# An empty put, epsilon on VectorE, and two contexts moved into the rows' return

### What is the reference?

```python
def _layernorm(x, axis=-1, eps=1e-05):
    m = jnp.mean(x, axis=axis, keepdims=True)
    v = jnp.var(x, axis=axis, keepdims=True)
    return (x - m) / jnp.sqrt(v + eps)

def _moe_forward(x, gate_w, wi_gate, wi_up, wo):      # first layer: routed
    ...
    for k in range(TOP_K):
        ...
        pos_all = jnp.cumsum(onehot, axis=0) - 1
        pos = jnp.take_along_axis(pos_all, eid[:, None].astype(jnp.int32), axis=1)[:, 0]
        valid = pos < capacity
        disp = jnp.zeros((E, capacity, D), x_flat.dtype).at[eid, pos_c].add(jnp.where(valid[:, None], x_flat, 0.0))
        gate = jax.nn.silu(jnp.einsum('ecd,efd->ecf', disp, wi_gate))
        up = jnp.einsum('ecd,efd->ecf', disp, wi_up)
        expert_out = jnp.einsum('ecf,edf->ecd', gate * up, wo)
        tok_out = expert_out[eid, pos_c]
        out = out + jnp.where(valid[:, None], ew[:, None] * tok_out, 0.0)

def _L1_xattn_ref(query, key, value, Wq, bq, Wk, bk, Wv, bv):   # second attention
    q = jnp.einsum('bld,de->ble', query, Wq) + bq
    k = jnp.einsum('bld,de->ble', key, Wk) + bk
    v = jnp.einsum('bld,de->ble', value, Wv) + bv
    ...

x = x + jnp.tanh(g_xattn[0]) * _L0_xattn_ref(_layernorm(x, axis=-1), ctx_512, ...)
x = x + jnp.tanh(g_ffn[0]) * _L0_ffn_ref(_layernorm(x, axis=-1), ...)
x = x + jnp.tanh(g_xattn[1]) * _L1_xattn_ref(_layernorm(x, axis=-1), ctx_512, ctx_512, ...)
x = x + jnp.tanh(g_ffn[1]) * _L1_ffn_ref(_layernorm(x, axis=-1), ...)
```

### Which lines change?

An indirect put with all its targets out of bounds is issued by GpSimd ahead of the real ones, and the reads wait for one more put. Epsilon is added by VectorE behind the aggregation, instead of by GpSimd. The last two value contexts (j = 6 and 7) are computed and copied out in the rows' return, in place of four unread products there; four unread products are added ahead of the transposition of the first expert's rows.

```diff
@@ sync engine
-            sp.wait_ge(put_out, 16 * 2 * NT)
+            sp.wait_ge(put_out, 16 * (2 * NT + 1))
@@ GpSimd
                 pool.wait_ge(stats_in[i], end)
-                link(pool.tensor_scalar(ln_rstd[:, tiles], ln_mv[:, tiles, 1], EPS, None, ALU.add))
                 pool.tensor_tensor(ln_rstd[:, tiles], ln_rstd[:, tiles], half_neg[:, tiles],
                                    ALU.pow).then_inc(rstd_in[i], 1)
...
+            const(pool.iota(put_none[:, :], pattern=[[0, 1]], base=int(FAR), channel_multiplier=0))
...
             pool.wait_ge(zeroed, 16 * N_ZERO)
+            pool.wait_ge(h_in[1], 1)
+            put_rows(0, put_none[:, :])
             pool.wait_ge(put_in, 1)
@@ ScalarE
-            for j in range(2 * B):
+            def take_context(j):
...
+            for j in range(KV1_FIRST):
+                take_context(j)
             routed_experts()
...
             for e in range(E):
                 take_weights1(e)
+            for j in range(KV1_FIRST, 2 * B):
+                take_context(j)
             take_rows(0)
@@ VectorE
+            def padded_variance(i, first, end):
+                dve.tensor_scalar(ln_rstd[:, first:end], ln_mv[:, first:end, 1], EPS, None,
+                                  ALU.add).then_inc(stats_in[i], end - first)
...
                 for t in tiles:
-                    dve.bn_aggr(ln_mv[:, t, :], ln_stats[:, t, :]).then_inc(stats_in[i], 1)
+                    ins = dve.bn_aggr(ln_mv[:, t, :], ln_stats[:, t, :])
+                link(ins)
+                padded_variance(i, *groups_of(i)[s])
@@ TensorE
+                pe.wait_ge(put_in, 2)
+                for _ in range(4):
+                    pe.matmul(bank(7), ones_b[:, 0:P], ones_b[:, 0:BANK], start=True, stop=True)
                 transpose_rows(0)
...
                             if e == 0:
-                                pe.wait_ge(kv1_act, 2 * B - 2)
+                                pe.wait_ge(kv1_act, KV1_FIRST)
...
                         if i == 1:
                             pe.wait_ge(wt_in[0], 3 * E)
-                            pe.wait_ge(kv1_act, 2 * B)
...
-                if j >= 4:
+                if j >= KV1_FIRST:
+                    pe.wait_ge(wt_in[1], max(e for e in range(E) if W1_BANK[e] == KV1_BANK[j]) + 1)
+                elif j >= 4:
                     pe.wait_ge(kv1_act, j - 3)
...
-            for j in range(2 * B):
+            for j in range(KV1_FIRST):
                 context(j)
...
             for e in range(E):
                 turn_weights1(e)
-            unread(4)
+            for j in range(KV1_FIRST, 2 * B):
+                context(j)
             pe.wait_ge(got_in[0][0], 16)
             unread(7)
```

More of the change, by code:

```diff
@@ L185, in flamingo_gated_kernel @@
         put_at = sb("put_at", [P, 2, NT], U32)
+        put_none = sb("put_none", [P, 1], U32)
         rank_off = sb("rank_off", [P, NST])
@@ L422, in flamingo_gated_kernel @@
         FAR = 1.0e6
-        N_CONSTS = 14
+        N_CONSTS = 15
         DOWN_AFTER = 1
         KV1_BANK = [2, 3, 4, 5] * 2
+        KV1_FIRST = 2 * B - 2
         N_IN_LATE = 10
@@ L770, in _, with put_rows, put @@
                     rstd_group(1, *groups_of(1)[0])
-            def put(t, k):
+            def put_rows(t, where):
                 pool.indirect_dma_start(out=rows_in[0:E * SLOTS, :],
-                                        out_offset=bass.IndirectOffsetOnAxis(ap=put_at[:, k, t:t + 1], axis=0),
+                                        out_offset=bass.IndirectOffsetOnAxis(ap=where, axis=0),
                                         in_=h_rows[:, t, :], in_offset=None, bounds_check=last_slot,
                                         oob_is_err=False).then_inc(put_out, 16)
+            def put(t, k):
+                put_rows(t, put_at[:, k, t:t + 1])
             pool.wait_ge(zeroed, 16 * N_ZERO)
+            pool.wait_ge(h_in[1], 1)
+            put_rows(0, put_none[:, :])
             pool.wait_ge(put_in, 1)
@@ L1432, in row_statistics @@
                     for n in range(t + 1 - TPH, t + 1):
-                        dve.bn_aggr(ln_mv[:, n, :], ln_stats[:, n, :]).then_inc(stats_in[3], 1)
+                        ins = dve.bn_aggr(ln_mv[:, n, :], ln_stats[:, n, :])
+                    link(ins)
+                    padded_variance(3, t + 1 - TPH, t + 1)
             def add_values(t):
@@ L2015, in values1 @@
                 pe.wait_ge(p1t_in, t + 1)
+                if t == 0:
+                    pe.wait_ge(kv1_act, 2 * B)
                 if t >= 2:
```

### What did one profiled run look like?

One profiled execution on the slowest core, in us unless ns is written; L12 is line 12 of the kernel. 1 busy time (PEld: TensorE's weight loads), 2 busy tenths in 40 slices (PEclk: granted clock), 3 DMA queues, 4 the chain that ended last, 5 costly groups with the idle time before them and its releaser, 6 DMA issues.

```text
span 346.6 us, 7547 instructions
## 1 busy us (share of the span) xinstructions
PE 317.8 (92%) x2909; PEld 193.2 (56%) x2911; DVE 223.2 (64%) x537; ACT 195.8 (56%) x417; POOL 116.7 (34%) x209
## 2 busy tenths in 40 slices
PE   8889979989999999899875999999996899999996
PEld 3435733444444444444563767777795357766665
DVE  4989798888989989686342034322331866779665
ACT  3447598888988988786263753233345265512221
POOL 6476631426344242231755003333443211110000
PEclk9989999999999999999997899999999999999999
DMA  7949796931246006330531570000000400000101
GB/s 172 213 86 201 154 184 146 208 61 53 106 123 187 5 6 182 88 102 2 148 110 34 135 199 12 20 10 19 21 20 16 121 2 0 3 0 0 32 1 30
DMA packets 35827, 27.83 MB, mean 80 GB/s; under 512 B 5627, under 2 KB 33070, under 8 KB 35792
## 3 DMA queue, kind: packets, MB, share of 16 engines
q1 hardware_dynamic: 33965, 25.04, 29.6%
q0 software_dynamic: 1280, 1.88, 1.7%
q10 hardware_dynamic: 547, 0.44, 0.5%
HBM read 11.89 MB, written 5.26 MB: 49 GB/s over the span
## 4 chain that ended last, share of the span: by engine, by line
PE 70%; DVE 7%; SPq 6%; ACT 5%; issue 5%; DMA 4%; another core or an unknown queue 1%; POOL 1%; DVEq 0%; ACTq 0%
PE psum L1641 11%; PE psum L1835 11%; PE psum L1916 7%; PE psum L1583 4%; PE psum L1904 4%; PE psum L1823 4%; PE psum L1607 3%; PE psum L1773 3%; PE psum L1659 2%; DVE nmax L1174 2%; SPq L544 2%; PE psum L2019 2%; PE psum L1610 2%; PE psum L2011 1%; PE psum L1534 1%
## 5 line engine op out<-in xcount | busy, mean ns | idle before, releaser
L1174 DVE TENSOR_REDUCE nmax<-psum 128x2 f32<-128x1024 f32 (+2 forms) x88 | 103.3, 1214 | 13.8 <-PE psum L1583 9.2
L911 ACT ACTIVATE parts<-psum 128x512 f32<-128x512 f32 (+1 forms) x88 | 45.2, 568 | 8.4 <-PE psum L1607 8.0
L795 POOL DMA_INDIRECT rows_back<-qcat,back_at x24 | 22.9, 953 | 54.7 <-ACT qcat L944 47.3
L1835 PE MATMUL psum<-p_more,kcat 128*128 128x320 f32 (+2 forms) x160 | 40.3, 396 | 1.0 <-DVE p_more L1305 0.7
L1835 PEld LDWEIGHTS psum<-p_more,kcat 128*128 128x128 f32 x160 | 26.1, 190 | 9.4 <-issue 1.1
L1309 DVE TENSOR_TENSOR qcat<-psum,qk_r 128x320 f32<-128x320 f32 (+2 forms) x40 | 16.6, 422 | 22.3 <-ACT qk_r L952 15.7
L952 ACT ACTIVATE qk_r<-psum 128x320 f32<-128x320 f32 (+2 forms) x40 | 15.2, 384 | 26.0 <-PE psum L1835 22.4
L1641 PE MATMUL psum<-parts,v_aug 128*9 128x256 f32 (+1 forms) x352 | 28.2, 366 | 0.0
L1916 PE MATMUL psum<-h_t,kcat 128*128 128x512 f32 x60 | 28.1, 594 | 0.0
L1641 PE MATMUL psum<-qk_r,v_aug 128*9 128x256 f32 (+1 forms) x160 | 27.1, 370 | 0.0
L1583 PE MATMUL psum<-kcat,qcat 64*128 64x512 bf16 x128 | 25.3, 392 | 1.6 <-DMA qcat<-parts 1.6
(11 more groups left out here) (247 smaller groups left out, 642.8 us busy)
## 6 DMA issues: line engine op xcount, KB each, us to landing
kcat<-parts SPq DMA_DIRECT2D x18, 192.0 KB, 3.9
qcat<-parts SPq DMA_DIRECT2D x21, 128.0 KB, 3.8
kcat<-ones_b SPq DMA_DIRECT2D x8, 192.0 KB, 4.7
kcat<-in_L_ffn_wi_gate_dram SPq DMA_DIRECT2D x6, 256.0 KB, 4.3
kcat<-in_L_ffn_wi_up_dram SPq DMA_DIRECT2D x6, 256.0 KB, 4.6
kcat<-in_L_ffn_wo_dram SPq DMA_DIRECT2D x6, 256.0 KB, 5.6
parts<-in_L_ffn_w_dram SPq DMA_DIRECT2D x3, 512.0 KB, 5.5
rows_in<-zeros SPq DMA_DIRECT2D x1, 1290.0 KB, 5.7
```

What stands on the lines that cost most here:

```text
L795: pool.indirect_dma_start(out=rows_back[:, :], out_offset=bass.IndirectOffsetOnAxis(ap=back_at[0:m, e, t:t + 1], axis=0), in_=eo[0:m, e % ...
L911: act.activation(p_slots[u % NPT][:, 0:w], s2_bank(s2_place[u])[:, 0:w], ACT.Exp, scale=SCALE).then_inc(p_in, 1)
L1174: dve.tensor_reduce(dst[:, :, n * g:n * (g + 1)], src.rearrange("p (r q k) -> p r q k", r=PAR, q=n), AX.X, ALU.max, negate=True).then_inc( ...
L1835: ins = pe.matmul(gate_up_bank(i, m)[:, 0:end - first], w_t[e][:, m, f * P:(f + 1) * P], xs_t[:, e % 2, first:end], start=True, stop=True)
```

### How fast was the old version?

| | |
|---|---|
| time, median of 3 runs | 344.47 us (342.94 to 344.77) |
| the profiled execution | 348.34 us, its span 346.6 us |
| TensorE matmuls (PE) busy | 317.8 us, 92% |
| VectorE (DVE) busy | 223.2 us, 64% |
| ScalarE (ACT) busy | 195.8 us, 56% |
| GpSimd (POOL) busy | 116.7 us, 34% |

### Faster or slower?

Slower: a run takes 0.61% more time than it did.

The changed kernel took 347.05 us (median of 20 runs, 346.04 to 348.81), the kernel before 345.57 us (median of 20 runs; four of them were slow executions of 354 to 358 us, which every ratio here leaves out, and without them the median is 345.11 us). The ratio is 1.0061 with a 95% interval of 1.0043 to 1.0079: 2.1 us slower, at least 1.5 and at most 2.7. The forecast was 0.3 us faster.

A forecast was written before the change was run, and what follows sets the result against it. TensorE was taken to bound the kernel where the change acts, with VectorE on the path at the start and in the return. Terms -0.9 + 0.1 + 0.4 - 0.1 + 0.2 = -0.3 us gave 344.1 us, range 342.8 to 345.3.

The forecast's parts named there:

- Epsilon in the rows' return: Rows' return, VectorE: one more small operation and an aggregation wait, 0.2 us a group, 0.4 us before the first normalised rows.
- a gain of 0.1 us in the third group: Rows' return, third statistics group: GpSimd's 0.24 us addition goes, helping by about 0.1 us.
- Epsilon at the start: Kernel start, VectorE on the path: one group of statistics adds 0.2 us.
- The contexts' move: Ahead of the routed experts, TensorE: two value contexts leave (1.79 us), four unread products enter (0.86 us), gain 0.9 us.
- cost in the return: Rows' return, TensorE: contexts replace four unread products; it finishes about when normalised rows are ready, cost 0 to 0.2 us.
- The argument on slack: Before the first expert: rows read back some 6 us early, so an empty put in GpSimd's idle time buys nothing.
- The strongest way to the other side: Rows' return: contexts hold TensorE 1.8 us, VectorE's additions cost 0.6 us, about 346.0 us; slower by over 0.5% 0.09.

### Why was the prediction wrong?

**The main cause.** The change made the kernel 2.1 us slower (ratio 1.0061, interval 1.0043 to 1.0079). The main cause that the runs show is epsilon's addition on VectorE, the largest part that could be isolated; about 1.2 us of the 2.1 us has no place in the traces. With the addition as the only change the kernel took 1.0042 (1.0011 to 1.0073) of the time before, and in a second kernel that had it and one more wait on GpSimd 1.0064 (1.0031 to 1.0097). Giving the addition back to GpSimd in the changed kernel left a ratio of 1.002 (0.9976 to 1.0065), which does not settle it by itself. The two contexts alone measured 0.9999 (0.9967 to 1.0031), the empty put alone 1.0034 (1.0008 to 1.0059), and 1.0004 (0.9963 to 1.0045) where it was issued 5 us earlier.

**Epsilon in the rows' return: forecast 0.4 us less 0.1 us, measured 0.9 to 1.1 us alone.** This is a step that failed, by its sizes and by a gain that did not come. The prediction put 0.2 us on each of the two groups of layer-norm statistics ahead of the first normalised rows. Each group costs 0.26 us in the trace: the next operation on VectorE starts 0.43 us after the start of the aggregation and not 0.17 us, since the addition waits for the whole aggregation to end. It also counted a gain of 0.1 us in the third group, since GpSimd's addition (0.24 us) goes. VectorE's own order undid that: the maximum of the next scores stands right behind the new addition and came 0.26 us later, and the exponential and all the tiles of the second attention wait for that maximum. The stretch from the first add of returned rows to the last add took 73.9 us in the kernel before and 75.0 and 74.8 us in the two kernels with only epsilon moved; 0.2 us of the 75.0 us was a wait for returned rows that landed late.

**Epsilon at the start: forecast 0.2 us, measured about 0.85 us.** The first cast came 0.25 us later behind the inputs' statistics (0.94 us from the start of these statistics and not 0.69 us), as forecast. Then the first scores came 0.5 to 0.8 us later still after that cast, in all three kernels with epsilon and in none of the five without (12.2 us, against 11.4 to 11.6 us). The last copies that lay out the queries landed 4.7 us after their issue with it, 3.9 to 4.2 us without it. By the traces this step missed most, by about 0.65 us: the prediction took a later start to be passed on one for one through DMA. Why the copies take longer was not found. Nor is it shown that the whole 0.85 us reaches the end: from the first scores to the last 24 matmuls of the first attention's values it took 145.4 to 147.9 us in the profiled executions of eight kernels, the two compared and six with a part of the change (146.0 us before, 146.1 us with the whole change, 147.9 us with epsilon alone), and the kernel with the contexts alone had its first scores at 20.40 us, as late as the changed kernel (20.45 us), and a time like that of before. The issues of the three layouts on the sync engine's queue and their landing (us, least, median and greatest), with epsilon alone:

```profile
L553 SPq DMA_DIRECT2D qcat<-parts x3: 597/602/684, 14.5 to 15.8; - x3
DMA to landing us min/median/max: 3.4/4.0/4.7
```

and with the empty put alone:

```profile
L554 SPq DMA_DIRECT2D qcat<-parts x3: 597/599/727, 14.1 to 15.4; - x3
DMA to landing us min/median/max: 3.6/3.9/3.9
```

**The contexts' move: gain forecast 0.9 us, measured 0.9 us in its place; cost in the return forecast 0 to 0.2 us, measured 0.4 us alone.** From the first context to the first rows' transposition 6.2 us passed in place of 7.1 us, so that term was right. In the return the unread products that stood behind the old four kept their number. With the contexts alone TensorE was busy with them until 271.47 us, 5.1 us after the first add of returned rows, and the transposition of the normalised rows began then, where it had begun 4.4 us after that add; the rows had been ready for about 0.6 us. With the whole change epsilon makes the rows themselves that late, so the contexts add nothing there. By these sizes the move alone should have left a gain of 0.5 us; timed alone it measured 0.9999, and its interval (0.9967 to 1.0031) holds both that gain and none.

**The empty put: forecast nothing, measured 1.0034 alone, cause open.** The argument on slack held for what it spoke of: in the changed kernel the rows were still read back some 2 us before the first expert needed them. But the put changed what TensorE did elsewhere. In all four traces with an empty put TensorE stood idle for 1.8 to 1.9 us before it turned the last values of the first attention, between 167.8 and 171.7 us; in the four traces without, for 0.21 us. But the time from the last values' matmuls to the first context was 24.3 us both with the put alone and with the contexts alone, and over all eight traces 23.9 to 27.7 us with a put and 24.2 to 27.4 us without one, so it is not shown that this idle time is the 1.2 us. The put issued 5 us earlier had the idle time too and a ratio of 1.0004 (0.9963 to 1.0045). A cost of the put is thus measured once, and neither confirmed nor excluded by the second kernel.

**The sum.** With the sizes of the traces, it is 0.25 + 0.6 us at the start, -0.9 us for the contexts and +0.9 us in the return, where both parts meet: 0.85 us slower, against -0.3 us forecast. The measured 2.1 us leaves 1.2 us, about what the put measured alone, but nothing in the traces shows that it is the put's: this last part has a size but no place in the profile. One place where it may lie, and that no run excludes, is TensorE's clock: over the executions behind the ratios the mean granted clock was 0.984 in the changed kernel and 0.986 to 0.989 in all others, the kernel before among them. I estimate from this 1 to 4 us more at the lower of the two levels, at half the speed, which would cost at most 2 us; what brought the clock down is not shown. The range's upper end, 345.3 us, was too close for another reason as well: the three times of before that it started from had a median of 344.47 us, and the median of the same kernel behind the ratio was 345.11 us. The strongest way to the other side that the prediction named, the contexts holding TensorE by their full 1.8 us, did not happen; it cost 0.4 us.

### What carries over to other kernels?

A small operation moved to an engine that is itself on the path costs more than its duration: count the wait for the result before it, whose tail was overlapped, and what stands behind it in that engine's order in every group, also where the other engine's step gets shorter. Work used to fill a wait has to be taken out product for product when real work takes its place; here, with the contexts moved and nothing else, the filling that stayed became what the next step waited for, at 0.4 us. And when a change has three parts of half a microsecond each, time them one by one, since one profile of each kernel can stand the other way round than the times.

### What did the runs show of the hardware?

**VectorE and GpSimd hold each other up, and who comes first decides who pays.** In the changed kernel GpSimd's memset of one partition began at 5.56 us, 0.05 us ahead of two copies on VectorE (start us, us; VectorE's timeline, then GpSimd's):

```profile
5.61 1.40 DVE L1079 COPY b_perm<-b_rows 3x128 f32<-3x128 f32 x1
5.79 1.28 DVE L1079 COPY w_perm<-w_q 128x128 f32<-128x128 f32 x1
7.00 0.24 DVE L1079 COPY w_perm<-w_cq 128x128 f32<-128x128 f32 x1
```

```profile
5.56 1.37 POOL L679 MEMSET c_t<- 1x1536 f32 x1 [0.70 <-DVE h_rows L1104]
```

In the kernel before the copies came first and took 0.25 us each, and the memset took 1.96 us and not 1.37 us:

```profile
5.62 0.25 DVE L1067 COPY b_perm<-b_rows 3x128 f32<-3x128 f32 x1
5.80 0.25 DVE L1067 COPY w_perm<-w_q 128x128 f32<-128x128 f32 x1
```

```profile
5.76 1.96 POOL L678 MEMSET c_t<- 1x1536 f32 x1 [0.70 <-DVE h_rows L1086]
```

The Trainium skill, page "SBUF — State Buffer", section "SBUF: two separate sides", says that GpSimd and a VectorE operation in a two-port mode share a port pair as an exclusive lock, which whichever starts first keeps for the whole instruction while the other blocks. The trace agrees: the held copies end within 0.15 us of the memset. Here it cost at most 0.3 us, since VectorE's next statistics began at 7.34 us, and at 7.0 to 7.4 us in the seven kernels in which the copies were not held, and the kernel in which the memset had to wait for the copies was no faster.

**An indirect put that writes nothing moves the first put's longer issue onto itself.** The empty put took 1.26 us of GpSimd and the first real one then 0.99 us; without it the first real one took 1.26 us. The first real one also came sooner: it began 0.45 us after the start of the operation that makes its targets in the four kernels with an empty put, and 1.05 us after it in the four without. Nothing was won by that, as GpSimd waited afterwards for statistics (4.57 us in the changed kernel, 2.72 us in the kernel before).

**TensorE's clock can fall after such idle times, and does not always.** In the changed kernel TensorE was busy for 0.40 us of the 2 us before 172 us, and the granted clock was 0.50, its lower level of 1.2 GHz, in the next 2 us while it was busy throughout:

```profile
170.00:172.00 2.00, 0.40 (x4) 0.41 (x5) 0.69 (x1) 0.00 (x0) 1.51 (x2) 1.00 0.21 68
172.00:174.00 2.00, 2.00 (x11) 1.67 (x9) 0.26 (x1) 0.60 (x1) 1.41 (x2) 0.50 1.03 250
```

In the kernel with the contexts alone it was busy for 0.13 us of the 2 us before 186 us, and the clock stayed at 1.00:

```profile
184.00:186.00 2.00, 0.13 (x2) 0.00 (x0) 1.12 (x7) 0.58 (x2) 0.84 (x2) 1.00 0.10 33
186.00:188.00 2.00, 1.84 (x15) 1.58 (x16) 1.09 (x5) 2.00 (x6) 1.56 (x2) 1.00 0.07 22
```
